# A send's pace in a fused two-layer kernel: one row transfer at a time, later expert passes, one more batch on VectorE

### What is the reference?

```python
x = L0_attn_x                                   # (8, 512, 128) f32
xn = _layernorm(x, axis=-1)
s = _L0_attn_ref(xn, ...)                       # windows of 10 and 20 tokens, then a GELU FFN
g = _silu(_L0_ffn_ref(xn, ...))                 # routed experts + shared expert
x = x + s * g
xn = _layernorm(x, axis=-1)
s = _L1_attn_ref(xn, ...)
g = _silu(_L1_ffn_ref(xn, ...))
x = x + s * g

def _L0_ffn_ref(xt, ...):
    scores = softmax(xt @ gate_w.T)
    idx = top_k(scores + gate_b, 2)[1]
    h1 = einsum('td,efd->etf', xt, w1) + b1;  h3 = einsum('td,efd->etf', xt, w3) + b3
    y = einsum('etf,edf->etd', swiglu(h1 * h3), w2) + b2
    routed = einsum('te,etd->td', cw, y)        # cw: the two scores, zero elsewhere
    shared = swiglu((xt @ sw1.T + sb1) * (xt @ sw3.T + sb3)) @ sw2.T + sb2
    return routed + shared
```

### What does the change do?

Five things are changed, all in the first half:

- The sends stand in the list as 64 items, one for each transfer, from slot 8 on in steps of 0.28 (before: 32 pairs from slot 2.9 on in steps of 0.5).
- Each send waits for a step of the shared expert's passes (`PACE`): number n for event 16 + 5n/8 of the list of eight events a pass. The first waits for the third pass's first gate product, the last for the seventh pass's output.
- All sorted passes stand six slots later (the first at slot 31, not 25; the last ends at slot 101, not 95; the batches end at slot 92 as before).
- `EARLY` is 3: the third batch's window products, subtraction, scaling and value products move from GpSimd to VectorE.
- GpSimd's addition of the FFN's bias (`tail` 3) stands 3.0 slots later, and VectorE's step 7 of a window (a bias addition) 0.6 slots later.

```diff
-EARLY = 2
+EARLY = 3
+SEND_GAP = 6
+PACE = ("gused", "lused", "gg", "lc", "th", "a", "y", "yev")
...
-MOVED = {'POOL': {... 'send': -5.1, ... ('tail', 3): 0.1, ...}, 'DVE': {... ('window', 7): -0.4, ...}, ...}
+MOVED = {'POOL': {... ('tail', 3): 3.1, ...}, 'DVE': {... ('window', 7): 0.2, ...}, ...}
...
-    for g in range(TILES):
-        put(ROUTE_PARTS + 1 + g // 2, ("send", g))
+    for n in range(2 * TILES):
+        put(ROUTE_PARTS + 1 + 0.28 * n, ("send", n))
     put(ROUTE_PARTS + 20, ("trig",))
     for k in range(PASSES):
-        at = start + step * k
+        at = start + step * k + SEND_GAP * (k >= B)
...
                 elif what == "send":
-                    g = a[0]
-                    if g == 0:
+                    g, k = divmod(a[0], 2)
+                    if a[0] == 0:
                         pool.wait_ge(sem["pos"], 2)
                         pool.wait_ge(sem["zero0"], 16 * 3)
-                    for k in range(2):
-                        pool.indirect_dma_start(XS0D, bass.IndirectOffsetOnAxis(POS[0][:, k, g:g + 1], 0), XN[:, g, :],
-                                                None).then_inc(sem["sent"], 16)
+                    p, event = divmod(16 + 5 * a[0] // 8, len(PACE))
+                    pool.wait_ge(sem[PACE[event]], p + 1)
+                    pool.indirect_dma_start(XS0D, bass.IndirectOffsetOnAxis(POS[0][:, k, g:g + 1], 0), XN[:, g, :],
+                                            None).then_inc(sem["sent"], 16)
```

More of the change, by code:

```diff
@@ L64 @@
 BLOCKS_AT = SEND_AT + 72
-MOVED = {'POOL': {('window', 11): 0.1, 'send': -5.1, ('tail', 2): 1.0, ('qk', 6): -0.6, 'sub1': -1, ('qk', 5): -1, 'split': 3.5, 'mul0': 0.3, ('qk', 2): 1.3, ('less', 0): 1.1, 'mul1': -1.1, ('tail', 3): 0.1, ('even', 0): -0.9, ('less', 1): -1.3}, 'DVE': {('less', 0): 0.9, ('even', 0): 0.6, ('even', 1): 0.3, ('tail', 1): 0.7, 'yev': 1.4, ('window', 14): -1.5, ('qk', 9): 1.5, ('window', 18): 0.1, ('qk', 6): 0.4, ('window', 11): 1.0, ('qk', 8): 0.1, ('qk', 7): 0.3, ('window', 20): -0.6, 'clip': 0.1, 'act': 0.4, ('window', 13): 0.6, ('window', 10): -0.5, ('window', 7): -0.4, 'mul0': 1.5, ('qk', 0): 1.5, ('qk', 2): -0.3, ('less', 1): -1}, 'PE': {'down_e': 1.7, ('tail', 6): -1, ('window', 10): 1.5, ('tail', 7): -0.8, ('window', 8): 0.8, 'sorted': -3.0, ('tail', 1): -0.6, ('tail', 0): -0.7, ('tail', 4): 0.5, ('pair', 1): 1, ('window', 4): -0.4, ('window', 3): -0.1, ('window', 6): 0.1}, 'ACT': {('tail', 6): -1, ('tail', 2): 0.3, ('window', 3): 0.8, 'split': -2.3, 'sorted': -2.6, ('window', 12): 0.4, 'silu': 1, ('gate', 0): -0.4, ('tail', 5): -0.5, ('tail', 0): -0.6, ('tail', 4): -0.3}, 'plan': {'period': 9, 'step': 3, 'start': 1}, 'SP': {('window', 14): 2.1, ('pair', 0): 2.2, 'yev': 5.5, 'split': 5.4}}
@@ new lines @@
+MOVED = {'POOL': {('window', 11): 0.1, ('tail', 2): 1.0, ('qk', 6): -0.6, 'sub1': -1, ('qk', 5): -1, 'split': 3.5, 'mul0': 0.3, ('qk', 2): 1.3, ('less', 0): 1.1, 'mul1': -1.1, ('tail', 3): 3.1, ('even', 0): -0.9, ('less', 1): -1.3}, 'DVE': {('less', 0): 0.9, ('even', 0): 0.6, ('even', 1): 0.3, ('tail', 1): 0.7, 'yev': 1.4, ('window', 14): -1.5, ('qk', 9): 1.5, ('window', 18): 0.1, ('qk', 6): 0.4, ('window', 11): 1.0, ('qk', 8): 0.1, ('qk', 7): 0.3, ('window', 20): -0.6, 'clip': 0.1, 'act': 0.4, ('window', 13): 0.6, ('window', 10): -0.5, ('window', 7): 0.2, 'mul0': 1.5, ('qk', 0): 1.5, ('qk', 2): -0.3, ('less', 1): -1}, 'PE': {'down_e': 1.7, ('tail', 6): -1, ('window', 10): 1.5, ('tail', 7): -0.8, ('window', 8): 0.8, 'sorted': -3.0, ('tail', 1): -0.6, ('tail', 0): -0.7, ('tail', 4): 0.5, ('pair', 1): 1, ('window', 4): -0.4, ('window', 3): -0.1, ('window', 6): 0.1}, 'ACT': {('tail', 6): -1, ('tail', 2): 0.3, ('window', 3): 0.8, 'split': -2.3, 'sorted': -2.6, ('window', 12): 0.4, 'silu': 1, ('gate', 0): -0.4, ('tail', 5): -0.5, ('tail', 0): -0.6, ('tail', 4): -0.3}, 'plan': {'period': 9, 'step': 3, 'start': 1}, 'SP': {('window', 14): 2.1, ('pair', 0): 2.2, 'yev': 5.5, 'split': 5.4}}
```

### What did one profiled run look like?

How to read it: one execution, slowest core, us unless ns; L and a number is a source line. 1 busy time by engine, 2 the same in 40 slices (tenths; PEclk the granted TensorE clock), 3 DMA queues, 4 the chain that set the end, 5 groups by cost and what they waited for, 6 DMA issues and landing times.

```text
span 1388.1 us, 16106 instructions
## 1 busy us (share of the span) xinstructions
PE 976.8 (70%) x5318; PEld 524.7 (38%) x5318; DVE 885.4 (64%) x1405; ACT 651.5 (47%) x965; POOL 593.2 (43%) x569
## 2 busy tenths in 40 slices
PE   6463467787777422457767877899997867787784
PEld 5231234354444212223222322588884322323231
DVE  6562776656565326989797575666666785666761
ACT  3231245545454230324636666544434746566574
POOL 6277546767773344574234666000003630506210
PEclk9976688989898755557879797999999988989899
DMA  8614345564545338042234352565565153434400
GB/s 252 241 46 119 119 117 154 140 160 134 163 133 148 70 39 111 16 76 44 25 54 83 47 108 40 171 203 192 196 196 93 44 84 40 62 54 62 70 16 18
DMA packets 90765, 143.58 MB, mean 103 GB/s; under 512 B 17721, under 2 KB 48058, under 8 KB 90682
## 3 DMA queue, kind: packets, MB, share of 16 engines
q1 hardware_dynamic: 82010, 124.97, 37.9%
q0 software_dynamic: 8192, 16.79, 5.1%
q10 hardware_dynamic: 480, 0.79, 0.4%
HBM read 58.17 MB, written 40.37 MB: 71 GB/s over the span
## 4 chain that ended last, share of the span: by engine, by line
PE 31%; DVE 10%; ACT 9%; DMA 6%; issue 4%; SPq 3%; POOL 3%; ACTq 0%; DVEq 0%; POOLq 0%
PE PS L916 7%; PE PS L875 6%; ACT P L983 5%; PE PS L935 4%; PE PS L893 4%; DMA KS<-MAG 4%; PE PS L855 3%; SPq L489 3%; DVE MX L1697 3%; PE PS L839 2%; PE PS L673 1%; ACT MAG L983 1%; PE PS L678 1%; POOL YG L1281 1%; PE PS L900 1%
## 5 line engine op out<-in xcount | busy, mean ns | idle before, releaser
L1697 DVE TENSOR_REDUCE MX<-PS 128x2 f32<-128x1024 f32 x256 | 306.8, 1222 | 154.8 <-PE PS L855 148.9
L983 ACT ACTIVATE P<-PS 128x1024 f32<-128x1024 f32 x256 | 262.2, 1024 | 203.2 <-PE PS L893 199.4
L855 PE MATMUL PS<-KS,QS 62*128 62x512 f32 x512 | 143.9, 559 | 76.0 <-DVE MX L1697 43.9
L1281 POOL DMA_INDIRECT A<-Y1D,POS x64 | 61.7, 964 | 276.4 <-DMA Y1D<-YE 184.8
L893 PE MATMUL PS<-QS,KS 64*128 64x512 f32 x512 | 126.9, 492 | 73.2 <-ACT P L983 61.6
L875 PE MATMUL PS<-P,V 128*32 128x512 f32 x1024 | 159.8, 701 | 0.1
L855 PEld LDWEIGHTS PS<-KS,QS 62*128 62x128 f32 x512 | 55.6, 214 | 224.4 <-DVE MX L1697 98.3
L916 PE MATMUL PS<-XRH,WH 128*128 128x512 f32 (+1 forms) x276 | 103.1, 415 | 1.3 <-DVE A L1632 1.3
L893 PEld LDWEIGHTS PS<-QS,KS 64*128 64x128 f32 x512 | 55.4, 213 | 123.1 <-ACT P L983 104.0
L772 PE MATMUL PS<-XST,WB 128*128 128x512 f32 x184 | 97.6, 672 | 0.0
L1300 POOL DMA_INDIRECT XS1D<-XN,POS x64 | 63.2, 988 | 63.6 <-DVE MX L1697 41.9
(11 more groups left out here) (213 smaller groups left out, 1829.2 us busy)
## 6 DMA issues: line engine op xcount, KB each, us to landing
WH<-W1SD SPq DMA_DIRECT2D x23, 704.0 KB, 4.7
WS<-WD SPq DMA_DIRECT2D x64, 200.0 KB, 4.3
QS<-EH SPq DMA_DIRECT2D x64, 128.0 KB, 4.1
KS<-EH SPq DMA_DIRECT2D x60, 128.0 KB, 5.7
WB<-in_wb SPq DMA_DIRECT2D x23, 322.0 KB, 2.9
XS<-XS0D SPq DMA_DIRECT2D x23, 256.0 KB, 4.1
Y0D<-YE SPq DMA_DIRECT2D x23, 256.0 KB, 4.2
XS<-XS1D SPq DMA_DIRECT2D x23, 256.0 KB, 3.8
```

The lines of the kernel that those rows point to most:

```text
L855: signal(pe.matmul(PS[:, s % 4, :], QS[rows, u % 3, hp, 128 * t:128 * t + 128], KS[rows, u % 3, hp, :], start=True, stop=True), "ms")
L983: act.activation(*a, **k).then_inc(sem[name], 1)
L1281: pool.indirect_dma_start(dst[:, k, t, :], None, src, bass.IndirectOffsetOnAxis(pos[:, k, g:g + 1], 0)).then_inc(sem[name], 16)
L1697: go("mx", dve.tensor_reduce(MX[:, u % 2, t].rearrange("p (o h) -> p o h", o=2)[:, :, hp], PS[:, s % 4 - 1:s % 4 + 1, :], AX.X, ALU.max))
```

### What were the times without the change?

| | |
|---|---|
| median of 3 runs | 1393.81 us (1392.92 to 1397.48) |
| the profiled execution | 1389.88 us, span 1388.1 us |
| PE busy, share of the span | 976.8 us, 70% |
| DVE busy | 885.4 us, 64% |
| ACT busy | 651.5 us, 47% |
| POOL busy | 593.2 us, 43% |
| GpSimd's 64 sends (L1248) | 67.1 us busy, from 70.9 to 158.8 us |
| the last expert output of the first half (L1549, VectorE) | starts at 469.48 us |

### What happened to the run time?

Slower: a run takes 1.4% more time than it did.

The kernel became slower. The changed kernel takes 1411.39 us (median of 9 runs, 1409.81 to 1418.72), the kernel before 1393.08 us (10 runs): a ratio of 1.0135, 95% interval 1.0114 to 1.0155, about 18 us. The profiled execution of the changed kernel took 1417.53 us, that of before 1389.88 us; both lie toward the ends of their runs, so their spans differ by 27.6 us and not by 18. The traces are therefore compared by marks inside the first half.

A forecast was written before the change was run, and what follows sets the result against it. It took waits between in-order engines, no engine being full, to bound the first half. Gains of 9, 8 and 5 us, together 22, less 14 for two late passes, gave 1393.8 less 8, 1386 us, 8 times in 10 between 1372 and 1400.

The forecast's parts named there:

- The first stall goes: ScalarE's 25.56 us before the second load of weights, behind 40 GpSimd sends: most goes with only 16 sends ahead.
- the 20 us taken: Time taken as freed ahead of the first batch's result, before subtracting what the sends' later landing takes back.
- The sends start near 82 us and end at 166 to 170: GpSimd's 64 sends: start near 82 us, not 71; end at 166 at the earliest, more likely 170, against 158.8.
- The first batch's result comes 9 us earlier: First batch's result, at 209.21 us before: about 9 us earlier, 20 us freed less what the later landing takes back.
- The third batch on VectorE and fewer passes save 8 us up to the second result: Up to the second result: quicker products on VectorE, GpSimd freed, one or two sorted passes fewer, 8 us saved.
- The bias addition behind the value products saves 5 us: GpSimd's bias addition behind the value products, not ahead of them: about 1 us a batch, 5 us in all.
- Two passes behind the last batch cost 14 us: Behind the last batch's result: two sorted passes at 7 us each, 14 us lost.
- The other side: First half: sends land near 180, VectorE gains nothing, late passes cost 14 less some 5; about 1402 us; slower by over 0.3%: 0.18.

The follow-up runs named there:

- the two repairs made alone: The changed kernel with SyncE's pass loads six slots later, 1397.4 us; the changed kernel without the sends' waits for the shared passes, 1400.9 us.
- both repairs together: The changed kernel with SyncE's pass loads six slots later and without the sends' waits for the shared passes: 1384.8 us, 0.9941 of the kernel before.

### Why was the prediction wrong?

The main cause of the measured outcome: SyncE issues its DMAs in order, and the change left its load of the first sorted block, which waits for all 64 sends, where it was, while the sends end 15.5 us later (last one issued at 173.4 and not 157.9 us). The queue stood 51.6 us (17.9 before), the third load of split weights and the second batch's spreading stood behind it, ScalarE idled 30.3 us and VectorE 22.9 us, and a lead of 28.5 us was lost. With SyncE's loads moved six slots later as the passes were, the changed kernel took 1397.4 instead of 1411.4 us; without the sends' waits, which only delay the first send and all behind it, 1400.9 us; with both 1384.8 us, against 1393 of the kernel before.

The prediction was 1386 us, 8 us faster. It went through these steps:

- *The first stall goes.* ScalarE's 25.6 us behind 40 sends were to vanish mostly. Right: with 17 sends ahead of GpSimd's first split part 6.8 us were left, and the seventh shared pass came out at 150.6 and not 179.1 us. The gain was even larger than the 20 us taken.
- *The sends start near 82 us and end at 166 to 170.* Nearly right: they started at 82.8 and ended at 174.3 us, 15.5 us later than before, of which 11 had been seen. The sum had 1.26 us for each send; some take up to 1.6 us, and leaving the split part out they followed each other every 1.35 us on average already in the kernel before.
- *The first batch's result comes 9 us earlier*, from 20 us freed less what the later landing takes back. This is the step that failed, and the main cause lies in it. The prediction named the queue and what stands in it, and then took 9 us without adding up the chain behind the landing. The kernel before shows that chain: about 6 us in SyncE's queue from the first sorted block's load to where the spreading can go (160.47 to 166.65), and 30.7 us from the spreading's first DMA to the first result (178.53 to 209.21). With the prediction's own landing at 170 us these give an estimate of 207 us for the result, 2 us earlier than before and not 9. What waits for the landing can't be earlier than the landing plus its own chain, however far ahead the rest is. Measured: the queue went on at 175.6 us and the result came 34.8 us behind it, at 210.4, 1.2 us later than before. With the sends' waits taken out it came 34.4 us behind the landing, with the third batch back on GpSimd 36.2.
- *The third batch on VectorE and fewer passes save 8 us up to the second result.* Wrong in sign: 43.5 against 38.8 us, 4.7 us more. With that batch back on GpSimd the same stretch took 40.8 us, and with only the passes moved, in the kernel before, 40.7 us. Each of the two parts thus lengthens this stretch, by some 2 to 3 us. The batch brought VectorE 7.5 us of work there (27.4 against 19.9), and GpSimd's relief bought nothing: GpSimd was busy for 26.2 of the 38.8 us before, so it hadn't been full. The granted TensorE clock of the stretch was 0.90 before, 0.82 with the batch back on GpSimd and 0.73 in the changed kernel; what share the clock has in the 4.7 us isn't shown. Ahead of the first result the move did help: undone, the sends ended 8.5 us later and the kernel took 1418.0 us.
- *The bias addition behind the value products saves 5 us.* No saving shows: five periods took 193.4 against 193.0 us, and the last 24.1 against 21.9. The addition wasn't moved by itself, so what it does alone stays open; with only the passes moved, in the kernel before, the five periods took 189.6 us.
- *Two passes behind the last batch cost 14 us.* The mechanism was right, the size too large: 15.8 us against 6.6, so 9.3. A pass with nothing beside it takes about 4.5 us, not the 7 of a period that it shares with a batch's tail. The passes moved alone, in the kernel before, cost 10.4 us of the kernel's time (7.5 to 13.4), of which its trace shows 2.5 in the first half.

The sum: instead of -9 -8 -5 +14 = -8 us, the marks give +1.2 +4.7 +2.6 +9.3, together +17.7 us unrounded, at the end of the first half, and the medians +18.3. So beside the lead at the first result two more terms failed: the 8 us of the third batch and fewer passes, and the 5 us of the bias addition. With the queue repaired alone (SyncE's loads six slots later) the first result came 15.8 us earlier than before, more than the 9 forecast, and the last output still 3.8 us later than before: the stretch to the second result took 7.1 us more, the last passes 9.2 us more. The other side had been named with its mechanism, the landing of the sends as a cap, at 1402 us. It was taken as the less likely case, though with the estimate of 2 us in place of 9 the prediction's own sum comes to 1392 us, no gain. The measured 1411 lies beyond the other side too.

Why the third load waits at all is plain from the program: it reads nothing of the sends, it merely stands behind a load that does. That load's own wait is needed, since it reads the rows that the sends write. The Trainium skill, DMA: Bandwidth & Descriptors, section "Two DMAs through the same engine are not ordered", has it that a DMA which reads what an earlier one wrote must be issued only once the first one's semaphore has come, and that a common queue is no substitute; no run here tried it otherwise.

### What carries over to other kernels?

When work is moved later in a static schedule, move the issue of its loads with it, on the engine that issues them too: an early load that must wait for late data holds every DMA behind it in that queue (here for 51.6 us). Before crediting a freed stall, take the next event that all engines need (here the landing of the last send) and add the chain behind it; a lead that meets such an event is worth nothing until the event itself moves. And where transfers already run back to back, as the sends did here, a wait ahead of the first only makes the last one late (by 10.2 us).

### What did the runs show of the hardware?

One instruction of GpSimd can hold VectorE up. VectorE's timeline in the changed kernel:

```profile
93.77 0.68 DVE L1539 SCALAR_TENSOR_TENSOR AA<-UL 128x512 f32<-128x512 f32 x1
...
106.27 2.24 DVE L1539 SCALAR_TENSOR_TENSOR AA<-UL 128x512 f32<-128x512 f32 x1
```

The same product of 512 columns takes 0.68 us beside one of GpSimd's sends (93.17 to 94.12 us) and 2.24 us where it starts 0.01 us after GpSimd's split part, which runs from 106.26 for 1.68 us: it ends 0.57 us after that one does. The Trainium skill, SBUF — State Buffer, section "SBUF: two separate sides", says that a VectorE operation with two SBUF inputs and a GpSimd operation that reads SBUF take a shared pair of ports by an exclusive lock for the whole instruction. By that rule, the trace agrees: 2.24 is close to 1.68 and 0.68 added.

The second halves, the same work in every kernel, took from 918.5 to 928.6 us in the profiled executions (918.6 before, 928.5 in the changed kernel, 928.6 with the loads moved, 918.5 without the pace). So one trace against another can be off by 10 us, as much as a term of this sum, and why isn't shown. Against the kernel before, the marks of the first half and the medians agree within 1 us for the changed kernel and within 2 us for the two repairs made alone; for both repairs together they are 3 us apart (5.0 and 8.0 us faster), and for the passes moved alone 6 us (2.5 and 8.9 us slower).
